# Reordering one software-pipelined step: the output projection between the gate/up halves, separate waits for the gate and up parts, masks one step later, a new VectorE order

**Profile.** The page is one execution under the profiler, slowest core; times in us unless marked ns, Lnnn a source line. Parts: engine busy times, 40 slices in busy tenths (PEclk is TensorE's granted clock), DMA queues, the critical chain, the costliest instruction groups (busy, mean ns, idle before and its releaser), DMA issues.

```text
span 605.8 us, 14672 instructions
## 1 busy us (share of the span) xinstructions
PE 524.9 (87%) x5120; PEld 454.9 (75%) x5120; DVE 526.8 (87%) x1535; ACT 261.4 (43%) x613; POOL 287.1 (47%) x439
## 2 busy tenths in 40 slices
PE   0766776999999999999999999999999999886674
PEld 0655655788888888888888888888888888676563
DVE  2797765999999999999999999999999999766971
ACT  1434346444444554445544455454444444331221
POOL 2244434455555555555555555555555555443411
PEclk9888789999999999999999999999999999998996
DMA  6400000000000000000000000000000000000000
GB/s 186 130 2 1 10 12 10 1 19 18 17 21 10 11 19 19 18 21 18 18 19 19 20 18 19 20 18 19 18 21 10 10 10 3 10 10 9 11 17 23
DMA packets 14046, 13.14 MB, mean 22 GB/s; under 512 B 2576, under 2 KB 13712, under 8 KB 13968
## 3 DMA queue, kind: packets, MB, share of 16 engines
q1 hardware_dynamic: 13968, 12.13, 6.6%
HBM read 7.93 MB, written 4.19 MB: 20 GB/s over the span
## 4 chain that ended last, share of the span: by engine, by line
PE 64%; issue 12%; DVE 11%; POOL 6%; ACT 5%; DMA 1%; SPq 1%; DVEq 0%; POOLq 0%; ACTq 0%
PE bank L788 16%; PE bank L873 11%; PE bank L820 9%; PE bank L795 5%; PE bank L731 4%; PE bank L907 4%; PE bank L770 4%; PE bank L834 3%; DVE late L1176 2%; PE bank L758 2%; DVE mix L1128 2%; ACT late L552 2%; POOL hq L431 1%; POOL rstd L370 1%; PE bank L648 1%
## 5 line engine op out<-in xcount | busy, mean ns | idle before, releaser
L1128 DVE SCALAR_TENSOR_TENSOR mix<-shift,mu,x_t 128x128 f32<-128x128 f32 x256 | 109.0, 477 | 1.9 <-POOL shift L406 1.9
L370 POOL TENSOR_TENSOR rstd<-veps,neg_half 128x1 f32<-128x1 f32 x96 | 56.4, 596 | 82.3 <-DVE veps L1075 82.3
L873 PE MATMUL bank<-down_t,hq_t 128*128 128x256 f32 x384 | 90.5, 386 | 1.8 <-ACT hq_t L611 1.8
L431 POOL TENSOR_TENSOR hq<-late,h_scale 128x704 f32<-128x704 f32 x32 | 47.4, 1481 | 94.2 <-DVE late L987 94.2
L547 ACT COPY scores<-bank 128x512 f32<-128x512 f32 x128 | 65.8, 600 | 58.5 <-PE bank L731 58.5
L788 PE MATMUL bank<-gu_hi,xq_hi 128*128 128x352 f32 x256 | 68.3, 348 | 24.8 <-DVE late L1176 23.0
L388 POOL TENSOR_SCALAR_AFFINE_SELECT scores<-scores 128x512 f32<-128x512 f32 x128 | 81.8, 672 | 5.0 <-ACT scores L547 5.0
L873 PEld LDWEIGHTS bank<-down_t,hq_t 128*128 128x128 f32 x384 | 73.1, 194 | 11.6 <-ACT hq_t L611 2.7
L788 PEld LDWEIGHTS bank<-gu_hi,xq_hi 128*128 128x128 f32 x256 | 41.9, 189 | 41.8 <-issue 33.6
L820 PE MATMUL bank<-mix,proj_t 128*128 128x128 f32 x512 | 65.5, 283 | 0.0
L820 PEld LDWEIGHTS bank<-mix,proj_t 128*128 128x128 f32 x512 | 63.2, 201 | 0.0
(11 more groups left out here) (124 smaller groups left out, 1115.1 us busy)
## 6 DMA issues: line engine op xcount, KB each, us to landing
x_tok<-in_L_attn_x_dram SPq DMA_DIRECT2D x32, 128.0 KB, 2.3
out_dram<-late_down SPq DMA_DIRECT2D x32, 128.0 KB, 1.7
late_down<-in_L_ffn_w_down_dram SPq DMA_DIRECT2D x1, 704.0 KB, 8.4
late<-in_L_ffn_w_gate_dram SPq DMA_DIRECT2D x1, 640.0 KB, 6.8
late<-in_L_ffn_w_up_dram SPq DMA_DIRECT2D x1, 640.0 KB, 7.0
scores<-in_L_attn_W_r_dram SPq DMA_DIRECT2D x1, 256.0 KB, 4.9
scores<-in_L_attn_W_v_dram SPq DMA_DIRECT2D x1, 256.0 KB, 5.2
scores<-in_L_attn_W_g_dram SPq DMA_DIRECT2D x1, 256.0 KB, 5.4
```

Source lines behind the costliest of these rows:

```text
L370: g.tensor_tensor(rstd[:, i:i + 1], veps[:, i:i + 1], neg_half, ALU.pow).then_inc((rstd_ready, x_rstd, y_rstd)[i], 1)
L431: g.tensor_tensor(blocks(hq[:, t.c % 2, 0:HID], nb), blocks(h_grid, nb), per_block(h_scale, nb), ALU.mult).then_inc(hq_ready, 1)
L873: mm = t_.matmul(B_PA[:, 0:C], hq_t[:, t.c % 2, j], down_t[:, j], start=(j == 0), stop=(j == NH - 1))
L1128: ins = v.scalar_tensor_tensor(mix[:, t0.c % 2, i, k], shift[:, t0.c % 2, k], mu[:, i, k:k + 1], x_t[:, t0.c % 2, k, 1:P + 1], ALU.mult, A ...
```

**Timings so far.**

| | before |
|---|---|
| median of 3 executions | 610.28 us (609.59 to 610.87) |
| profiled execution: time / span | 607.9 us / 605.8 us |
| TensorE (PE) busy | 524.9 us, 87% |
| VectorE (DVE) busy | 526.8 us, 87% |
| GpSimd (POOL) busy | 287.1 us, 47% |
| ScalarE (ACT) busy | 261.4 us, 43% |
| DMA, mean rate | 22 GB/s |
| chain that ended last | PE 64%, issue 12%, DVE 11%, POOL 6%, ACT 5% |

**Task.**

```python
# attention part: B=4, T=1024, C=256, 16 heads of D=16
xx = concat([x[:, 1:2], x[:, :-1]], axis=1) - x
xk, xv, xr, xg = (x + xx * m for m in (time_mix_k, time_mix_v, time_mix_r, time_mix_g))
r, k, v, g = xr @ W_r.T, xk @ W_k.T, xv @ W_v.T, sigmoid(xg @ W_g.T)
w = exp(-exp(time_decay))
# scan over t, per head: state = state * w + k_t v_t^T ; out_t = state @ r_t
y = (scan(r, k, v, w) * g) @ W_o.T
x = layernorm(x + (layernorm(y) * gamma + beta))
# feed-forward part: q() = FP4 quantize and dequantize in blocks of 16; hidden size 704
gate, up = q(x) @ q(w_gate).T, q(x) @ q(w_up).T
x = layernorm(x + q(silu(gate) * up) @ q(w_down).T)
```

**Modification.**

- TensorE: the output projection moves from the start of a step to between the transpose of v and the second half of gate/up, one step earlier for its tile (tile 3 in place of tile 4), and writes `B_S0` in place of `B_GATE`. G is projected between the two transposes (x and quantized x), so its tanh on ScalarE can come earlier; R and V wait for three mixes, K for the fourth and for that tanh.
- The gate part of each half signals for itself (`gate_done`), so ScalarE's SiLU can start before the up part is done; TensorE's gate part waits for the SiLU of the half before, its up part for the product of the half before.
- GpSimd: the four masks move from the end of the step of tile 2 to the start of the next step, and wait for the last of the mixes of the step before.
- VectorE: the same operations in a new order. `xgrid` moves behind `gate_heads`, `gate_power` and the second norm move in front of `hgrid(5)`, and G is the first mix.

```diff
             def step(tile, general):
                 ffn = 0 if general else FFN
+                t = None if general else tile(3)
+                if t is not None:
+                    wait(pool, mixed, t.count(4, 12))
+                    mask(t, 0)
+                    mask(t, 1)
+                    mask(t, 2)
+                    mask(t, 3)
                 t = tile(0)
...
-                t = None if general else tile(2)
-                if t is not None:
-                    mask(t, 0)
-                    mask(t, 1)
-                    mask(t, 2)
-                    mask(t, 3)
...
             def gate(t, i):
-                wait(act, gu_done, t.count(2, i + 1))
+                wait(act, gate_done, t.count(2, i + 1))
                 wait(act, hid_step, t.count(2, i - 1))
                 s.activation(sig_h[:, i], B_GATE[:, 0:HH], ACT.Silu).then_inc(sig_ready, 1)
...
+            def tanh_half(t, done):
+                if t is not None:
+                    wait(act, done, t.count(1, 1))
+                    wait(act, gate_pow_ready, t.count(1, -1))
+                    s.activation(sig_g[:, t.c % 2], B_PB[:, 0:256].rearrange("p (k n) -> p k n", k=KC),
+                                 ACT.Tanh, scale=0.5).then_inc(tanh_ready, 1)
...
                 if t is not None and not t.first():
                     move_x(t)
+                if not general:
+                    tanh_half(tile(1), g_done)
...
-                    wait(act, g_k_done, t.count(1, 1))
-                    wait(act, gate_pow_ready, t.count(1, -1))
-                    s.activation(sig_g[:, t.c % 2], B_PB[:, 0:256].rearrange("p (k n) -> p k n", k=KC),
-                                 ACT.Tanh, scale=0.5).then_inc(tanh_ready, 1)
+                    if general:
...
                     score(t, 0)
                     score(t, 1)
+                t = tile(5 + ffn)
+                if t is not None:
+                    gate(t, 0)
+                t = None if general else tile(2)
+                if t is not None:
                     score(t, 2)
                     score(t, 3)
                 t = tile(5 + ffn)
-                if t is not None:
-                    gate(t, 0)
-                    if drain:
-                        gate(t, 1)
+                if t is not None and drain:
+                    gate(t, 1)
...
+                wait(pe, ln_step, t.count(LN, 4 - 2 * LN))
...
-            def gate_up(t, i, ffn):
+            def gate_up(t, i):
                 if i == 0:
                     wait(pe, xq_t_ready, t.count(1, 1))
-                    wait(pe, ln_step, t.count(LN, LN * (1 + ffn) + 4))
-                wait(pe, sig_ready, t.count(2, i))
-                wait(pe, hid_step, t.count(2, i))
                 for b, o in ((B_GATE, 0), (B_UP, HID)):
+                    if b is B_GATE:
+                        wait(pe, sig_ready, t.count(2, i))
+                    else:
+                        wait(pe, hid_step, t.count(2, i))
 
 
                     parts = [(x, w, k) for x, w in ((xq_hi, gu_hi), (xq_hi, gu_lo), (xq_lo, gu_hi))
...
-                mm.then_inc(gu_done, 1)
+                    mm.then_inc(gate_done if b is B_GATE else gu_done, 1)
 
             def project_g(t):
                 for m in range(KC):
                     for k in range(KC):
-                        t_.matmul(B_PB[:, m * P:(m + 1) * P], proj_t[:, G, k, m * P:(m + 1) * P],
-                                  mix[:, t.c % 2, G, k], start=(k == 0), stop=(k == KC - 1))
-
-            def project_r_v(t, general):
-                ffn = 0 if general else FFN
-                wait(pe, mixed, t.count(4, 4))
-                if not general:
-                    wait(pe, h_t_ready, t.count(2, -10 - 2 * ffn))
+                        mm = t_.matmul(B_PB[:, m * P:(m + 1) * P], proj_t[:, G, k, m * P:(m + 1) * P],
+                                       mix[:, t.c % 2, G, k], start=(k == 0), stop=(k == KC - 1))
+                mm.then_inc(g_done, 1)
+
+            def project_g_first(t):
+
+                if t is not None:
+                    wait(pe, mixed, t.count(4, 1))
+                    wait(pe, h_t_ready, t.count(2, -10 - 2 * FFN))
                     wait(pe, s_moved, t.count(QUADS, 2 - 2 * QUADS))
                     wait(pe, tanh_ready, t.count(1, 0))
                     wait(pe, kd_ready, t.count(1, 0))
                     project_g(t)
 
+            def project_r_v(t, general):
+                ffn = 0 if general else FFN
+                wait(pe, mixed, t.count(4, 4 if general else 3))
                 wait(pe, ln2_step, t.count(LN2, 1 - (6 + ffn) * LN2))
                 wait(pe, h_t_ready, t.count(2, -10 - 2 * ffn))
                 wait(pe, rv_ready, t.count(1, 0))
...
                 else:
+                    wait(pe, mixed, t.count(4, 4))
+                    wait(pe, tanh_ready, t.count(1, 1))
                     for k in range(KC):
                         mm = t_.matmul(B_PB[:, C:2 * C], mix[:, t.c % 2, K, k], proj_t[:, K, k],
                                        start=(k == 0), stop=(k == KC - 1))
                 mm.then_inc(g_k_done, 1)
+
+            def project_out(t, general):
+
+                if t is not None:
+                    wait(pe, attn_ready, t.count(1, 1))
+                    wait(pe, ln_step, t.count(LN, 4 - LN))
+                    if not general:
+                        wait(pe, s_moved, t.count(QUADS, QUADS + 3))
+                    for k in range(KC):
+                        mm = t_.matmul(B_S0[:, 0:C], attn[:, t.c % 2, k], proj_t[:, 4, k],
+                                       start=(k == 0), stop=(k == KC - 1))
+                    mm.then_inc(wo_done, 1)
...
-                t = tile(4)
-                if t is not None:
-                    wait(pe, attn_ready, t.count(1, 1))
-                    wait(pe, sig_ready, t.count(2, -2 - 2 * ffn))
-                    wait(pe, ln_step, t.count(LN, 4 - LN))
-                    for k in range(KC):
-                        mm = t_.matmul(B_GATE[:, 0:C], attn[:, t.c % 2, k], proj_t[:, 4, k],
-                                       start=(k == 0), stop=(k == KC - 1))
-                    mm.then_inc(wo_done, 1)
+                if general:
+                    project_out(tile(4), general)
+                if not general:
+                    project_g_first(tile(1))
                 if not drain:
...
+                if not general:
+                    project_out(tile(3), general)
                 t = tile(5 + ffn)
                 if t is not None:
-                    gate_up(t, 1, ffn)
+                    gate_up(t, 1)
...
                         return
-                    if i == 0:
+                    if i == (R if general else G):
                         wait(dve, shifted, t0.count(1, 1))
...
-                        norm(k, B_GATE[:, 0:C], 0, ln_step, t4, 1)
+                        norm(k, B_S0[:, 0:C], 0, ln_step, t4, 1)
...
+                    wait(dve, gu_done, t5.count(2, i + 1))
                     wait(dve, sig_ready, t5.count(2, i + 1))
                     v.tensor_tensor(hid[:, i * HH:(i + 1) * HH], sig_h[:, i], B_UP[:, 0:HH], ALU.mult
...
+                def keys():
+
+                    if t1 is not None:
+                        wait(dve, g_k_done, t1.count(1, 1))
+                        wait(dve, tanh_ready, t1.count(1, 1))
+                        wait(dve, attn_ready if general else u_done, t1.count(1, -3))
+                        if general:
+                            v.tensor_copy(kd[:, t1.c % 4, 0:C], B_PB[:, C:2 * C]).then_inc(kd_ready, 1)
+                        else:
+                            v.tensor_tensor(heads(kd[:, t1.c % 4]),
+                                            B_PB[:, C:2 * C].rearrange("p (a b i) -> p a b i", b=2, i=D),
+                                            ipow.rearrange("p (a b i) -> p a b i", b=2, i=D), ALU.mult
+                                            ).then_inc(kd_ready, 1)
+
...
                 hgrid(0)
                 hgrid(1)
                 add_x1()
                 hgrid(2)
                 norm3(0)
                 norm1(0)
-                hgrid(3)
-                xstep(0)
+                norm3(1)
                 norm1(1)
-                norm3(1)
+                norm3(2)
                 norm1(2)
-                norm3(2)
                 low_x()
                 centred()
+                hgrid(3)
+                residual()
                 hgrid(4)
-                xstep(1)
-                residual()
-                if t1 is not None:
...
-                if general:
-                    for k in range(QN):
-                        xgrid(k)
+                xgrid(6)
                 gated(1)
```

More of the change, by code:

```diff
@@ L248, in build @@
         h_tr, down_done = sem("h_tr"), sem("down_done")
+        g_done, gate_done = sem("g_done"), sem("gate_done")
         x_moved, x_t_ready, rv_ready, v_tok_ready = (
@@ L588, in step @@
```

(86 more changed lines are left out.)

**After the run.** Faster: a run takes 4.3% less time than it did.

The changed kernel takes 583.4 us (median of 4, 582.7 to 584.2) against 609.9 us of the kernel before (608.8 to 610.9): a ratio of 0.9566, 95% interval 0.9545 to 0.9587, 4.3% faster.

What follows compares the result with a forecast made beforehand. TensorE's own work, about 15.35 us a step, was taken as the bound. 0.3 us a step over about 25 full steps (7.5 us) plus 0.5 us for filling and draining gave 610.3 - 8 = 602.3 us, range 595 to 610 us.

Steps and rivals of the forecast that it cites:

- Two terms of the sum: Gains expected: 0.3 us a step over about 25 full steps, 7.5 us; filling and draining perhaps 0.5 us more.
- the cause given for TensorE's wait: Second half of gate/up waits 0.4 us a step for VectorE's product; nearly full VectorE was said to cause it.
- the floor: Full steps: TensorE's own work, about 15.35 us a step, below which no order of work goes.
- less crowded: Filling and draining steps, described so, may give 0.5 us more.
- discount: Full steps: of TensorE's 0.45 us idle a step, only 0.3 us was expected to go.
- VectorE's relief: Masks pulled off mixes, x_grid off hq: VectorE gains some 1.5 us a step, mostly worth nothing as TensorE binds.
- The way to the other side: TensorE's hidden transposes come earlier, hgrid(5) and hgrid(6) later: 0.4 us a step longer waiting, 620 us; chance of slower 0.15.
- to fill the wait: Output projection put where TensorE waits 0.4 us a step for the product, before the second half of gate/up.

**Why the prediction was wrong.**

The forecast was 602.3 us, 8 us faster; measured were 583.4 us, 26.5 us faster. The direction was right. Two terms of the sum were far too small (0.3 us a step and 0.5 us for filling and draining), the cause given for TensorE's wait was wrong, and the floor came out close partly by luck.

**Main cause.** The gate and up parts of the feed-forward product got waits of their own. Alone, in the kernel before, that gave 592.9 us against 608.9 us: 16.1 us of the 26.5 us (2.9% of 4.3% by the ratios). With it taken out of the changed kernel, 14.1 us of the gain were lost (597.5 us). It does two things: TensorE starts the second half's gate part without waiting for VectorE's product (SiLU of the gate part times the up part), and ScalarE's SiLU starts when the gate part is done and not with the up part. The first alone gave 598.7 us, the second alone 604.8 us, and the second 596.8 us once SiLU also stood between the score copies: ScalarE had been executing four copies (305.91 to 307.97 us) before the SiLU that was ready earlier, at about 307.1 us. The Trainium skill says in "PSUM — Partial Sum Buffer", section "Engine vs sequencer instructions", that ScalarE's queue is strictly first in, first out; the trace agrees, with SiLU at 307.82 us.

The two losses aren't the same wait. In the kernel before, TensorE stopped for the product. With one wait again in the changed kernel it stopped for a score copy that a late SiLU held back (0.25 us idle in front of the output projection in 19 of 22 steps).

**Second cause, the drain.** I allowed 0.5 us for filling and draining together. Draining gave 10.7 us (113.6 to 102.9 us) and filling 0.7 us. This is the term that was most wrong, and it was not looked at: it was called "less crowded". In fact those steps, though half empty, took 14.5 to 16 us each before (the scaling of the quantized x, xq, of the last tiles starts at 519.96, 535.85, 550.37 and 566.34 us), because engines waited for each other in turn: VectorE 8.4 us for the output projection, which stood behind the down projection, with the hidden stages queued behind the norm that needed it; TensorE 8.4 us for the product. Afterwards they took 14.5, 12.3 and 11.2 us. The separate waits alone shortened the drain by 4.1 us; with the projection put back at the head in draining alone, the changed kernel lost 6.8 us (590.2 us). That is about the whole, though the parts don't simply add: the masks alone and VectorE's new order alone made the drain 1.4 and 2.3 us longer, and taking the separate waits out of the changed kernel cost only 2.8 us of it.

**The full steps: bound rightly named, discount wrong.** TensorE's own work is what bounds the full steps of the changed kernel: the step is 15.34 us with TensorE idle 0.3 us in 338.6 us, and with 0.87 us of matmuls added it grew by 0.87 us. But I took 0.3 of 0.45 us idle, for no reason in the profile, and 0.59 us went (13.0 us over 22 steps, where I had 7.5 us over 25). Two slips hid each other in the floor of 15.35 us: a step was taken as 15.8 us where it was 15.93 us, and the same working with 15.93 us gives 15.48 us; and TensorE's busy time was taken as fixed. It fell, with the same matmuls: 342.02 / 352.19 x 15.93 = 15.47 us before, 338.30 / 338.56 x 15.34 = 15.33 us after. It fell as well with the separate waits alone, which leave TensorE's order as it was: 238.32 / 240 x 15.42 = 15.31 us. Nor is 15.35 us a bound for every order: with the output projection at the head the step took 15.22 us.

Why removing 0.45 us of idle time gives more than 0.45 us, the starts show. From the transposes of v to the second half in one step of before, and then with the separate waits alone:

```profile
247.49 0.38 PE L935 MATMUL bank<-ident,rv 128*128 128x128 f32 x2
248.27 0.56 PE L788 MATMUL bank<-gu_hi,xq_hi 128*128 128x352 f32 x2 [0.40 <-DVE late L1176]
```

```profile
244.68 0.38 PE L938 MATMUL bank<-ident,rv 128*128 128x128 f32 x2
244.81 0.56 PE L791 MATMUL bank<-gu_hi,xq_hi 128*128 128x352 f32 x2
```

The second half starts 0.78 us after the transposes in before and 0.13 us after them without the wait. The stop so costs 0.65 us (0.64 us as the mean of the full steps), where the profile shows 0.40 us idle: in a stream the next matmuls start while the ones before still count as busy (here 0.13 us after the start of a pair recorded with 0.38 us). The matmuls behind the wait are not slower, 0.56 us in both. Some of the 0.64 us comes back elsewhere in the step, since the step fell by 0.50 us.

**VectorE's relief: real, and not the cause.** I said that the wait came from a full VectorE and that pulling masks off mixes and x_grid (the first stage of quantizing x) off hq (the scaling of the quantized hidden on GpSimd) would free 1.5 us. The overlaps did go: the mixes fell from 481 to 343 ns, x_grid from 1,009 to 418 ns, and the wait in front of kd is gone. But the masks moved alone gave 608.1 us against 608.9 us, and the new VectorE order alone made the kernel slower, 612.2 us. The first half's product, the one that TensorE waited for, had been waiting for SiLU and not for VectorE (17 times in 300 us VectorE stood idle for it, L1176 for ScalarE's L552; it starts 0.1 us after SiLU's end, 311.25 against 311.15 us); it was a matter of latency, not of load. The second half's product did wait for VectorE: SiLU ended at 314.56 us and it started at 316.06 us, behind four mixes beside the masks. With the masks moved alone that delay fell from about 1.5 to 0.7 us and the step only from 15.93 to 15.90 us. One step of before:

```profile
310.68 0.47 ACT L552 ACTIVATE late<-bank 128x352 f32<-128x352 f32 x1
...
311.25 0.52 DVE L1176 TENSOR_TENSOR late<-late,bank 128x352 f32<-128x352 f32 x1
...
314.10 0.46 ACT L552 ACTIVATE late<-bank 128x352 f32<-128x352 f32 x1 [1.12 <-PE bank L788]
...
316.06 0.51 DVE L1176 TENSOR_TENSOR late<-late,bank 128x352 f32<-128x352 f32 x1
```

The relief was also partly taken back: two operations on 16 and 44 values per partition went from 167 to 633 ns and from 186 to 539 ns, since they now stand beside hq and the masks. Lines of before and of after, 200 to 500 us, ns as the mean of one:

```profile
L975 DVE TENSOR_SCALAR h_scale<-h_scale 128x44 f32<-128x44 f32 x19 | 3.5, 186 | 0.7
L975 DVE TENSOR_SCALAR x_scale<-x_scale 128x16 f32<-128x16 f32 x19 | 3.2, 167 | 0.0
```

```profile
L1002 DVE TENSOR_SCALAR x_scale<-x_scale 128x16 f32<-128x16 f32 x19 | 12.0, 633 | 0.7
L1002 DVE TENSOR_SCALAR h_scale<-h_scale 128x44 f32<-128x44 f32 x20 | 10.8, 539 | 0.7
```

The Trainium skill ("SBUF — State Buffer", section "Who interferes with whom") describes an exclusive lock on a port pair that VectorE and GpSimd share: whoever issues first has it for the whole instruction, and the other blocks. The trace agrees: x_scale, started at 209.96 us, ended at 210.58 us, hq, started before it, at 210.55 us.

**The way to the other side** (hidden stages later, TensorE waiting for hq before it transposes the hidden) was a true one: it is what the new order did alone, with a wait for hq in each of 19 steps and 612.2 us. In the changed kernel TensorE waited for hq only twice in 300 us.

**The output projection between the halves** was to fill the wait. With separate waits there was no wait left to fill: put back at the head of all steps it gave 584.0 us, with full steps 0.12 us shorter. It earns its place in draining. G between the two transposes was not tried by itself.

**What to carry to other kernels.**

A short wait of the full engine can be the latency of a chain through three engines, and freeing the engine named in it can give next to nothing (0.8 us here). Let each link start as soon as its own operand is there, with one signal for the gate part and one for the up part, and look whether an in-order engine has other work queued ahead of it (8 us here). Price a stop by the starts of the instructions on both sides of it (0.65 us here) and not by the idle time shown (0.40 us). Read the filling and draining steps of a software pipeline by themselves: they may take as long as full ones though half empty (14.5 to 16 us before), and an order that is right for full steps can be wrong for them; here the best version changes place by stage, 578.7 us. A wait seen in one step can be the rare one: with one wait again, 3 of 22 steps were bound by hq and 19 by a score copy.

**What the runs showed that I had not expected.**

- The same matmuls in another order cost 0.12 us a step: 15.34 us with the output projection between the transposes of v and gate/up, 15.22 us with it between the transposes of x and G, with TensorE busy 99.8% or more in both. The trace says where: from the transposes of the quantized x to the projection of K it is 2.13 us in the first and 2.01 us in the second. Why, the runs don't say.
- VectorE can be busy 97.5% to 99% (234.08 and 238.01 of 240 us) without lengthening a step that TensorE bounds at 15.3 to 15.4 us; only at a step of 15.22 us did its old order cost 0.09 us.
- A tiny operation can be the costly one to place: 16 values per partition took 633 ns beside a GpSimd operation and 167 ns elsewhere.
- Moving the masks' lines changed nothing in the changed kernel (583.6 against 583.4 us): in GpSimd's own order they stand behind xq and ahead of the next shift either way, and the new VectorE order has the last mix ahead of the stage that xq waits for.
